# A graph cell with a precomputed table: five direct groups behind the last table tile, sixteen embedding slots

### Which function is being tuned?

```python
hidden = emb[items]                                        # (2048, 50, 128)
input_in = jnp.matmul(A[:, :, :n], hidden @ w_in.T + b_in) + b_iah
input_out = jnp.matmul(A[:, :, n:], hidden @ w_out.T + b_out) + b_oah
inputs = jnp.concatenate([input_in, input_out], axis=2)
gi = inputs @ w_ih.T + b_ih
gh = hidden @ w_hh.T + b_hh
i_r, i_i, i_n = jnp.split(gi, 3, axis=2)
h_r, h_i, h_n = jnp.split(gh, 3, axis=2)
resetgate = jax.nn.sigmoid(i_r + h_r)
inputgate = jax.nn.sigmoid(i_i + h_i)
newgate = jnp.tanh(i_n + resetgate * h_n)
return newgate + inputgate * (hidden - newgate)
```

### Which lines change?

The five direct entries now come behind the 49 tiles (54 entries), the embedding tiles have sixteen slots and the staged tiles seven. The last entry's two products are issued between the first aggregates, each gate pair is marked as soon as its own last row has been read, and ScalarE seeds a pair behind its mark. The first steps of the main stage are reordered around the five direct groups: group 2's aggregate follows the gates of group 0, and the aggregates of groups 5 and 6 follow the gates of group 4. The load of the wide bias goes to SyncE's queue, ahead of the embedding tiles, and `spread` to ScalarE's queue.

```diff
--- before.py
+++ after.py
@@ -28,20 +28,21 @@
 LINEAR = 640
 PART = LINEAR // 2
 TABLE_TILE = 256
-TABLE_SLOTS = 8
+EMB_SLOTS = 16
+STAGE_SLOTS = 7
 TABLE_TILES = -(-VOCAB // TABLE_TILE)
 TABLE_ROWS = TABLE_TILES * TABLE_TILE
 COPIES = TABLE_ROWS - VOCAB
 SPLIT_AT = 20
 ADJ_FROM = 10
 BANK = 512
-DIRECT, DIRECT_AT, DIRECT_STEP = 4, 13, 7
+DIRECT = 5
 ENTRIES = TABLE_TILES + DIRECT
 WARM = 8
 COLUMNS = 2 * (FULL_ROUNDS + 1) * BODY
 
 assert BODY % ROW_SLOTS == 0 and BODY % (X_SLOTS * AGG_BANKS) == 0 and BODY % (TRIO * ADJ_SLOTS) == 0
-assert DIRECT + TABLE_SLOTS <= ROW_SLOTS
+assert DIRECT + STAGE_SLOTS <= ROW_SLOTS and ENTRIES % (2 * PAIRS) == 0
 assert BODY % TAIL_SLOTS == 0 and GROUPS % 2 == 0 and LAST % 2 == 0 and ROW_SLOTS % 2 == 0
 
 
@@ -69,21 +70,8 @@
     return r + (s + n) // BODY, (s + n) % BODY
 
 
-def directs_before(i):
-    return min(DIRECT, max(0, -(-(i - DIRECT_AT) // DIRECT_STEP)))
-
-
 def direct_at(i):
-    g = directs_before(i)
-    return g if g < DIRECT and i == DIRECT_AT + g * DIRECT_STEP else None
-
-
-def tile_at(i):
-    return i - directs_before(i)
-
-
-def entry_of(t):
-    return next(i for i in range(t, ENTRIES) if direct_at(i) is None and tile_at(i) == t)
+    return i - TABLE_TILES if i >= TABLE_TILES else None
 
 
 def exists(r, s):
@@ -128,7 +116,7 @@
         near_index = sbuf("near_index", [128, BODY // ROW_SLOTS, 2 * ROW_SLOTS], i32)
 
         ident = sbuf("ident", [128, 128])
-        emb_rows = sbuf("emb_rows", [128, TABLE_SLOTS, 2, HIDDEN])
+        emb_rows = sbuf("emb_rows", [128, EMB_SLOTS, 2, HIDDEN])
         emb_high = sbuf("emb_high", [HIDDEN, 2, TABLE_TILE], f32r)
         emb_low = sbuf("emb_low", [HIDDEN, 2, TABLE_TILE], f32r)
 
@@ -156,9 +144,9 @@
         bias_tab_ready = sem("bias_tab_ready")
         w_high_ready = sem("w_high_ready")
         w_low_ready = sem("w_low_ready")
-        banks_marked = sem("banks_marked")
+        pairs_marked = sem("pairs_marked")
         zeroed = sem("zeroed")
-        emb_loaded = [sem(f"emb_loaded{s}") for s in range(TABLE_SLOTS)]
+        emb_loaded = [sem(f"emb_loaded{s}") for s in range(EMB_SLOTS)]
         ident_loaded = sem("ident_loaded")
         emb_transposed = sem("emb_transposed")
         w_tab_high_ready = sem("w_tab_high_ready")
@@ -168,7 +156,7 @@
         state_copied = sem("state_copied")
         linear_done = sem("linear_done")
         row_ready = sem("row_ready")
-        row_stored = [sem(f"row_stored{s}") for s in range(TABLE_SLOTS)]
+        row_stored = [sem(f"row_stored{s}") for s in range(STAGE_SLOTS)]
         lane_ready = sem("lane_ready")
         limit_ready = sem("limit_ready")
         wrap_ready = sem("wrap_ready")
@@ -207,10 +195,10 @@
         @block.sync
         def _(sp):
             def load_emb(t):
-                s, r = t % TABLE_SLOTS, t // TABLE_SLOTS
+                s, r = t % EMB_SLOTS, t // EMB_SLOTS
                 if r > 0:
-                    sp.wait_ge(state_copied, t - TABLE_SLOTS + 1)
-                    sp.wait_ge(emb_transposed, entry_of(t - TABLE_SLOTS) + 1)
+                    sp.wait_ge(state_copied, t - EMB_SLOTS + 1)
+                    sp.wait_ge(emb_transposed, t - EMB_SLOTS + 1)
                 sp.dma_start(emb_rows[:, s, :, :], emb_v[t]).then_inc(emb_loaded[s], 16)
 
             def load_block(r, s, half, b):
@@ -228,7 +216,7 @@
 
             load_emb(0)
             sp.dma_start(ident[:, :], identity).then_inc(ident_loaded, 16)
-            sp.dma_start(spread[:, :, :], b_agg).then_inc(spread_loaded, 16)
+            sp.dma_start(bias_tab[:, :], b_tab.partition_broadcast(128)).then_inc(biases_loaded, 16)
             for t in range(1, TABLE_TILES):
                 load_emb(t)
                 if t == ADJ_FROM:
@@ -277,8 +265,8 @@
                         out=rows[:, g, q, H_AT:ROW], out_offset=None, in_=emb,
                         in_offset=bass.IndirectOffsetOnAxis(ap=near_index[:, 0, 2 * g + q:2 * g + q + 1], axis=0),
                     ).then_inc(rows_loaded[g], 16)
-            for s in range(TABLE_SLOTS):
-                pool.wait_ge(row_stored[s], 16 * len(range(s, TABLE_TILES, TABLE_SLOTS)))
+            for s in range(STAGE_SLOTS):
+                pool.wait_ge(row_stored[s], 16 * len(range(s, TABLE_TILES, STAGE_SLOTS)))
 
 
             def step(r, s):
@@ -313,16 +301,16 @@
                 last.then_inc(const_summed, 1)
 
             def transpose_emb(i):
-                g, t = direct_at(i), tile_at(i)
+                g = direct_at(i)
                 if g is None:
-                    pe.wait_ge(emb_loaded[t % TABLE_SLOTS], 16 * (t // TABLE_SLOTS + 1))
+                    pe.wait_ge(emb_loaded[i % EMB_SLOTS], 16 * (i // EMB_SLOTS + 1))
                 else:
                     pe.wait_ge(rows_loaded[g], 32)
                 if i >= 2:
                     pe.wait_ge(emb_split, i - 1)
                 at = (i % 2) * BANK
                 for n in range(2):
-                    source = emb_rows[:, t % TABLE_SLOTS, n, :] if g is None else rows[:, g, n, H_AT:ROW]
+                    source = emb_rows[:, i % EMB_SLOTS, n, :] if g is None else rows[:, g, n, H_AT:ROW]
                     last = nc.tensor.transpose(agg_ps[:, at + n * 128:at + (n + 1) * 128], source, ident[:, :])
                 last.then_inc(emb_transposed, 1)
 
@@ -355,27 +343,28 @@
             linear(0, 0)
             transpose_emb(1)
             linear(0, 1)
-            for i in range(1, ENTRIES):
-                if i + 1 < ENTRIES:
-                    transpose_emb(i + 1)
+            for i in range(1, ENTRIES - 1):
+                transpose_emb(i + 1)
                 for n in range(2):
                     linear(i, n)
 
 
-            def mark_banks():
-                pe.wait_ge(row_ready, 2 * ENTRIES)
-                pe.wait_ge(w_high_ready, 2)
-                pe.wait_ge(w_low_ready, 2)
-                for pair in gate_ps:
-                    for q in range(2):
-                        last = nc.tensor.matmul(pair[:, q * BANK:q * BANK + GATES * HIDDEN], w_high[:, 0, 0:128],
-                                                w_high[:, 0, :], start=True, stop=True)
-                last.then_inc(banks_marked, 1)
+            def mark_pair(p):
+                pe.wait_ge(row_ready, 2 * ENTRIES - PAIRS + p + 1)
+                if p == 0:
+                    pe.wait_ge(w_high_ready, 2)
+                    pe.wait_ge(w_low_ready, 2)
+                for q in range(2):
+                    last = nc.tensor.matmul(gate_ps[p][:, q * BANK:q * BANK + GATES * HIDDEN], w_high[:, 0, 0:128],
+                                            w_high[:, 0, :], start=True, stop=True)
+                last.then_inc(pairs_marked, 1)
 
 
             def aggregate(r, s):
                 g = r * BODY + s
                 slot, adj_slot, c = s % ROW_SLOTS, (s // TRIO) % ADJ_SLOTS, s % TRIO
+                if is_first(r) and s < DIRECT:
+                    pe.wait_ge(row_ready, 2 * (TABLE_TILES + s + 1))
                 pe.wait_ge(rows_loaded[slot], 32 * (r * (BODY // ROW_SLOTS) + s // ROW_SLOTS + 1))
                 if c == 0:
                     pe.wait_ge(adj_loaded[adj_slot], 96 * (r * (BODY // (TRIO * ADJ_SLOTS)) + s // (TRIO * ADJ_SLOTS) + 1))
@@ -407,16 +396,28 @@
                                                 start=False, stop=(k == len(terms) - 1), skip_group_check=True)
                 last.then_inc(gates_summed, 1)
 
-            pe.wait_ge(row_ready, 2 * (DIRECT_AT + (DIRECT - 1) * DIRECT_STEP + 1))
             aggregate(0, 0)
+            linear(ENTRIES - 1, 0)
+            mark_pair(0)
+            linear(ENTRIES - 1, 1)
             aggregate(0, 1)
-            mark_banks()
+            mark_pair(1)
 
             def step(r, s):
                 ahead = later(r, s, 2)
-                if is_first(r) and s == 0:
-                    gates(r, s)
-                    aggregate(*ahead)
+                if is_first(r) and s < DIRECT:
+                    if s == 0:
+                        gates(r, s)
+                        aggregate(*ahead)
+                        mark_pair(2)
+                    elif s < DIRECT - 2:
+                        aggregate(*ahead)
+                        gates(r, s)
+                    else:
+                        gates(r, s)
+                        if s == DIRECT - 1:
+                            aggregate(r, DIRECT)
+                            aggregate(r, DIRECT + 1)
                     return
                 if exists(*ahead):
                     aggregate(*ahead)
@@ -429,8 +430,8 @@
             act.dma_start(w_tab_sb[:, :], w_tab).then_inc(tab_weights_loaded, 16)
             act.dma_start(w_all[:, :, :], w_ih.rearrange("n k c -> k n c")).then_inc(gate_weights_loaded, 16)
 
+            act.dma_start(spread[:, :, :], b_agg).then_inc(spread_loaded, 16)
             act.dma_start(bias_ih[:, :], b_ih.partition_broadcast(128)).then_inc(biases_loaded, 16)
```

(49 more changed lines are left out.)

### What does the profiler show before the change?

The page is one execution under the profiler, slowest core; times in us unless marked ns, Lnnn a source line. Parts: engine busy times, 40 slices in busy tenths (PEclk is TensorE's granted clock), DMA queues, the critical chain, the costliest instruction groups (busy, mean ns, idle before and its releaser), DMA issues.

```text
span 1416.0 us, 29688 instructions
## 1 busy us (share of the span) xinstructions
PE 1395.9 (99%) x8968; PEld 1392.1 (98%) x8968; DVE 1121.5 (79%) x2014; ACT 1008.6 (71%) x2157; POOL 845.5 (60%) x863
## 2 busy tenths in 40 slices
PE   8998999999999999999999999999999999999998
PEld 8998999999999999999999999999999999999998
DVE  7995877877877877877877877877877877877877
ACT  3333777777777777777777777777777777777776
POOL 4002776666666666666666666666666666666660
PEclk9999999999999999999999999999999999999999
DMA  9998999999999999999999999999999999999993
GB/s 336 413 407 324 349 372 346 334 340 338 332 338 335 337 328 333 336 333 337 338 337 339 331 338 326 337 339 329 337 337 334 336 329 332 342 332 330 339 341 108
DMA packets 166951, 473.62 MB, mean 334 GB/s; under 512 B 31232, under 2 KB 81984, under 8 KB 166912
## 3 DMA queue, kind: packets, MB, share of 16 engines
q0 software_dynamic: 65296, 320.31, 65.9%
q1 hardware_dynamic: 93856, 113.04, 24.7%
q10 hardware_dynamic: 7760, 39.78, 6.9%
HBM read 380.73 MB, written 92.27 MB: 334 GB/s over the span
## 4 chain that ended last, share of the span: by engine, by line
PE 96%; DMA 2%; DVE 1%; issue 0%; SPq 0%; ACT 0%; ACTq 0%; POOL 0%; DVEq 0%; POOLq 0%
PE gate_ps L405 60%; PE agg_ps L388 29%; PE gate_ps L339 5%; DMA emb_rows<-emb 1%; PE agg_ps L326 1%; DMA table<-rows 1%; DMA bias_tab<-b_tab 0%; DMA rows<-table,near_index 0%; DVE rows L549 0%; DVE diff L616 0%; DVE result L622 0%; SPq L220 0%; DVE clamped L581 0%; SPq L214 0%; DVE new L597 0%
## 5 line engine op out<-in xcount | busy, mean ns | idle before, releaser
L297 POOL DMA_INDIRECT rows<-table,near_index x812 | 823.6, 1014 | 501.0 <-issue 215.6
L405 PE MATMUL gate_ps<-w_high,x_high 128*125 128x384 f32 x1640 | 594.1, 362 | 1.1 <-ACT gate_ps L480 1.1
L405 PE MATMUL gate_ps<-w_high,x_low 128*125 128x384 f32 x1640 | 555.1, 338 | 0.0
L405 PE MATMUL gate_ps<-w_low,x_high 128*125 128x384 f32 x1640 | 551.5, 336 | 0.0
L388 PE MATMUL agg_ps<-adj,rows 125*128 125x150 f32 x3280 | 486.7, 291 | 5.3 <-DMA rows<-table,near_index 5.3
L388 PEld LDWEIGHTS agg_ps<-adj,rows 125*128 125x128 f32 x3280 | 464.4, 189 | 5.7 <-DMA rows<-table,near_index 5.6
L472 ACT ACTIVATE x_high<-agg_ps 128x500 fp32r<-128x500 f32 x410 | 243.9, 595 | 171.7 <-PE agg_ps L388 169.2
L490 ACT ACTIVATE rz<-gate_ps 125x512 f32<-125x512 f32 x410 | 244.7, 597 | 146.0 <-PE gate_ps L405 144.8
L597 DVE TENSOR_TENSOR new<-rz,rows 125x256 f32<-125x256 f32 x410 | 174.9, 427 | 193.0 <-ACT rz L490 183.0
L589 DVE TENSOR_TENSOR x_low<-agg_ps,x_high 128x500 fp32r<-128x500 f32 x410 | 279.1, 681 | 52.4 <-ACT x_high L472 11.9
L405 PEld LDWEIGHTS gate_ps<-w_high,x_high 128*125 128x125 f32 x1640 | 305.3, 186 | 1.4 <-DVE x_low L589 1.4
(11 more groups left out here) (41 smaller groups left out, 441.1 us busy)
## 6 DMA issues: line engine op xcount, KB each, us to landing
out<-result SPq DMA_DIRECT2D x205, 256.0 KB
adj<-adjacency SPq DMA_DIRECT2D x548, 75.0 KB
table<-rows ACTq DMA_DIRECT2D x49, 768.0 KB, 7.5
rows<-table,near_index POOLq DMA_INDIRECT x812, 6.5
adj<-adjacency SPq DMA_DIRECT2D x274, 37.5 KB
emb_rows<-emb SPq DMA_DIRECT2D x49, 128.0 KB, 7.4
item<-items POOLq DMA_DIRECT2D x1, 432.0 KB, 6.1
w_all<-w_ih ACTq DMA_DIRECT2D x1, 384.0 KB, 4.6
```

The costliest lines, as they stand in the source:

```text
L297: pool.indirect_dma_start(out=rows[:, slot, q, :], out_offset=None, in_=table, in_offset=bass.IndirectOffsetOnAxis(ap=near_index[:, part, ...
L405: last = nc.tensor.matmul(pair[0:HALF, q * BANK:q * BANK + GATES * HIDDEN], x[:, x_slot, 2 * n + q, 0:HALF], w[:, n, :], start=False, stop ...
```

### How fast was the old version?

| what | before |
|---|---|
| median of 3 runs | 1420.07 us |
| the profiled execution: its own time | 1417.8 us |
| its span | 1416.0 us |
| PE busy | 1395.9 us (99%) |
| VectorE busy | 1121.5 us (79%) |
| ScalarE busy | 1008.6 us (71%) |
| L339 (table matmuls), L326 (transposes): share of the chain that ended last | 5%, 1% |
| L405 (gates), L388 (aggregates): share of that chain | 60%, 29% |
| store of a table tile (L444) | x49, 768.0 KB, median 7.5 us to landing |
| load of an embedding tile (L214) | x49, 128.0 KB, median 7.4 us to landing |
| wait of PE L326 for emb_rows, 0 to 136 us | 2.1 us, 2 times, longest 1.2 |
| wait of PE L405 for the seed (ACT L480), 0 to 136 us | 1.1 us, once |
| wait of VectorE L537 (bias_gate) for bias_tab | 2.8 us, once |

### What did the forecast say?

The prediction took TensorE to bound the kernel almost everywhere. Gains of about 10 us less 5 us of costs gave net 5 us less: 1415 us, range 1411 to 1418.5.

### Faster or slower?

Change in run time: +0.67%.

The changed kernel takes 1428.62 us (median of 7 runs, 1425.74 to 1434.43), the kernel before 1419.04 us (7 runs): a ratio of 1.0067, 95% interval 1.0055 to 1.008. The ratio speaks of a slower kernel; the forecast was 1415 us, a faster one.

A forecast was written before the change was run, and what follows sets the result against it.

The forecast's parts named there:

- The change touches only the first 140 us: Whole kernel: only TensorE's idle time in the first 140 us was summed, for a net 5 us less.
- The wait for the first gathered rows: After four direct groups: TensorE's 5.28 us wait for the first table gather goes; 6.8 us together with the slow group.
- the slow group behind it: Group after the gather wait: takes 4.65 us instead of 3.12 at a lower clock; these 1.53 us go.
- ScalarE's seeds: Seed wait of 1.1 us: claimed to shrink as gate pairs are marked singly.
- the fifth direct entry: Table stage, behind the last tile: one more direct entry adds 1.99 us.
- splits: Hand-over to the main stage: aggregates 5, 6 and 7 nearly back to back cost about 1 us.
- embedding waits: Table stage: the embedding load that held TensorE some 2 us goes, as sixteen slots cover 32 us.
- earlier wide bias: Start of the kernel: loading the wide bias earlier saves perhaps 0.3 us.
- store waits: Late table stage: the store backlog must fit seven staging slots, costing an estimated 2 us of waiting.
- The strongest way to the other side: Table stage: backlog outgrows seven slots, TensorE waits some 10 us, clock falls; 1424 us; chance of slower 0.05.

The follow-up runs named there:

- 194: Instructions ahead of SyncE's loop in the changed kernel, 1428.62 us, and in the changed kernel with sixteen satisfied waits behind the loop, 1426.46 us (one run).
- 450: Instructions ahead of SyncE's loop in the kernel before with 496 satisfied waits put there: 1432.81 us, ratio 1.0091.
- 202: Instructions ahead of SyncE's loop in the kernel before, 1419.04 us; the changed kernel with sixteen satisfied waits there, 1416.84 us, has its loop as far in.
- 422: Instructions ahead of SyncE's loop in the kernel before with 440 satisfied waits there, 1420.84 us, and in the changed kernel with 456, 1419.72 us.

### Why was the prediction wrong?

**The main cause.** The changed kernel is slower because its code for SyncE, the engine that issues the adjacency loads, is eight instructions shorter ahead of the loop. After each of the nine jumps back SyncE stood still for 4.2 to 5.7 us while a queue that carries only instructions moved 45 packets more than before (63 against 18), and the first burst of six adjacency loads behind the jump took up to 5.9 us instead of 3.8. TensorE waited for that adjacency, 8.6 us in 8 recorded waits, and its groups fell back by 10.6 us from group 36 to group 369. With sixteen long satisfied waits (eight instructions) put ahead of the loop and nothing else changed, the kernel took 1416.84 us instead of 1428.62; with the same waits behind the loop, 1426.46 (one run). The kernel before, with idle instructions that put its loop 256 instructions behind the place that it has in the changed kernel, took 1432.81 us against 1419.12; with 28 idle instructions fewer, 1420.84. The Trainium skill (Runtime: NRT & Kernel Launch, section Instruction fetch mechanics) says that an engine streams its code in blocks of 256 instructions, holds two for most engines, and that a taken branch to a target outside them must fetch it before execution goes on. This case agrees: the 45 to 48 packets more appear in just the kernels that have the gaps at the jumps, and with 194 and with 450 instructions ahead of the loop, 256 apart, the second pause stands behind the same, the eighth, instruction of the loop.

**"The change touches only the first 140 us": wrong.** This is the step that failed. The forecast summed TensorE's idle time up to 140 us and put the rest of the kernel at no change, without a look at where the unchanged loop then stands in SyncE's program. With the loop moved back to its old place the change was worth 1418.71 - 1416.84 = 1.9 us, of a forecast 5; the shift cost 11.8.

**The wait for the first gathered rows goes: right.** The 5.28 us wait and the slow group behind it are gone, and so is the wait of 1.1 us for ScalarE's seeds. From the first aggregate to that of group 8 it took 30.11 us before (119.15 to 149.26) and takes 24.31 (124.40 to 148.71), 5.8 us less. The forecast for this part was 6.8 us for the first two and 1.1 for the seeds, less 1.99 for the fifth direct entry and 1 for splits, or 4.9. The wait ahead of group 7's aggregate, put at 1 us, was 0.47.

**The stage ahead of it: mis-sized.** The forecast gave the table stage 2 us of embedding waits that go and 0.3 us for an earlier wide bias, against 2 us of store waits, about nothing. The embedding waits, 2.1 us before, are gone. Yet the stage took 5.25 us more to the first aggregate (119.15 to 124.40), with 53 entries ahead of it in both. Two terms were off. First, store waits: the direction was right (each tile asks for 461 GB/s where the engines move 415), but ScalarE waited for stores in 32 tiles, 39.0 us in all, and the twenty tiles from 53.54 to 98.40 us took 44.9 us instead of 20 x 1.99 = 39.8, 5 us and not 2. The table stage ran at the rate of the stores, with seven slots in flight. Second, the start: the earlier wide bias was to save 0.3 us. But the load of spread, which TensorE needs ahead of the table's matmuls, went behind the two weight loads on ScalarE's queue and landed later; its matmul started at 8.00 us and not 6.24, and the second tile's at 14.20 and not 11.57. With both loads back on their old queues (and the loop in its good place) the kernel took 1415.56 us, 1.3 us less: the move of the two loads together costs and doesn't save.

**The strongest way to the other side.** It named 1424 us by the backlog of stores outgrowing seven slots, with a falling clock. The backlog was real and over twice the size put in the sum, but the granted clock stayed at 1.00 from 12 to 120 us, and the backlog isn't what made the kernel slower: with it in full and the loop in its place the kernel took 1416.84 us.

### What carries over to other kernels?

A loop that an engine jumps back to has a place in that engine's program, and adding or removing a few instructions ahead of it can bring a code fetch into every round: look at the packets of the instruction queues and at the issuing engine's gap behind the jump, and compare with the kernel before. Here a fetch alone (4.1 to 5.7 us) was hidden almost wholly by loads issued nine groups ahead, and a second pause in the middle of the first burst was not. A change to the prologue whose time shows up in the main loop is to be tried with idle instructions ahead of the loop before anything is said of the change itself.

### What did the runs show of the hardware?

- A fetch at the jump cost SyncE some 5 us, with the DMA engines near full (share 0.98 from 300 to 1000 us). What it would cost on idle DMA engines was not tried.
- The cost by place isn't one step. With 202 instructions ahead of the loop there was no fetch at the jump. With 422 there was one at each jump, and from group 36 to group 369 it cost 0.9 us in the kernel before and nothing in the changed one; the other 2 us that either lost stand ahead of the first jump, and their cause is open. With 194 and with 450, which lie 256 apart, there was a fetch and a second pause of 0.8 to 2.2 us within the first burst, and 11.8 and 13.7 us on the kernel.
- The main stage itself ran at 3.12 us a group in every kernel wherever the adjacency was in time.
